# Prologue waits split and reordered, steps moved in layers 0 and 1, paired down projections in layer 3

### What is the reference?

```python
# x: (8, 100, 128), ctx: (8, 1444, 128)
x = x + L0_xattn(ln(x), ctx, mask)    # q and k rms-normed per head of 8
x = x + L0_moe(ln(x))                 # 8 experts, 256 wide, top 2 of 2 of 4 groups
x = x + L1_xattn(ln(x), ctx)          # 16 heads of 64, no mask
x = x + L1_switch_attention(ln(x))    # self attention, 8 heads, 5 experts each, 3 kept:
    # q, k, v = sums over experts of gated x @ Wq, x @ Wk, x @ Wv
    # out = softmax(q k^T / 8) v;  y = sum over kept (h, e) of out[h] @ Wo[e]
x = x + L2_xattn(ln(x), ctx)          # heads of 8, biases
x = x + L2_moe(ln(x))                 # 16 experts, 64 wide, top 4
x = x + L3_xattn(ln(x), ctx, mask1)   # heads of 8, biases, full mask
x = x + L3_moe(ln(x))                 # 8 experts, hidden 192, top 2:
    # h = silu(x @ fc_a[e]) * (x @ fc_g[e]);  y += w[e] * (h @ proj[e])
```

### What does the change do?

The first waits are split: TensorE and ScalarE begin when the identity and the head sums have landed, and what they waited for besides is waited for at the first maximum of scores. The pad row and the experts' weights of layer 0 are loaded later, element 0's query and values earlier. The keys of elements 0 and 1 take banks 6 and 7 in turn. The norm of layer 0's keys comes at later steps, the values of an element in part earlier. The last sum and the output projection of layer 1's switch move into a lane of their own, some steps later. LIFTED has 19 steps where it had 15. Layer 3's down projections are issued in pairs of units, the 128-row matmuls of both first and then their 64-row ones.

```diff
 def key_steps(t):
-    return KEYS_AT.get(t, (0, 0, (1, 4, 7)))[2]
+    return (1, 2, 4) if t < 2 else KEYS_AT.get(t, (0, 0, (1, 4, 7)))[2]
+def key_banks(t):
+    return (6, 7, 6) if t < 2 else (6, 6, 6)
+def norm_steps(t):                      # before: 13 + 2 * ch
+    return (14, 14, 16) if t < 2 else (15, 17, 19)
+def side_at(t):                         # before: STEPS * (t - 1)
+    return STEPS * (t - 1) if t else -2 * STEPS
 def value_steps(t):
-    return (24, 25, 26, 27) if t in (2 * B, 2 * B + 1) else (16, 18, 19, 20)
+    return (24, 25, 26, 27) if t in (2 * B, 2 * B + 1) else (12, 16, 18, 20)
 def value_banks(t):
-    return (6, 7, 6, 7) if t in (2 * B, 2 * B + 1) else (7, 7, 6, 7)
+    return (6, 7, 6, 7) if t in (2 * B, 2 * B + 1) else (6, 7, 7, 7)
-DOWNS = {0: ((39, 6), (50, 7)), 2: ((36, 6), (39, 7), (43, 6), (44, 7)), 3: ((43, 6), (44, 7), (46, 6), (48, 7))}
+DOWNS = {0: ((39, 6), (50, 7)), 2: ((36, 6), (39, 7), (43, 6), (44, 7)), 3: ((43, 6), (43, 7), (46, 6), (46, 7))}
-LIFTED = (0, 1, 2, 30, 31, 32, 33, 40, 41, 42, 43, 44, 45, 46, 47)
+LIFTED = (0, 1, 2, 3, 7, 17, 18, 19, 20, 21, 31, 40, 41, 42, 43, 44, 45, 46, 47)
...
# layer 0's key steps: high 20 -> 22, rest 21 -> 23, middle 27 -> 29, low 28 -> 30, store 37 -> 39
...
             def weights():
-                yield -STEPS
+                yield 8
                 for n in ("wa", "wb", "w2"):
                     load(n, 0, "moe_in0")
                 yield STEPS
+                sp.dma_start(lift[PAD_ROW:PAD_ROW + 1, 1, :], a["padrow"][:, SP_ - CW:SP_]).then_inc(*did("lift_in", by=16))
...
-            for t, n in ((ident, "ident"), (headsum, "headsum"), (gqk, "gqk"), (own_dims, "own_dims")):
-                sp.dma_start(t[...], a[n]).then_inc(*did("const_in", by=16))
+            for t, n in ((ident, "ident"), (headsum, "headsum")):
+                sp.dma_start(t[...], a[n]).then_inc(*did("first_in", by=16))
...
+            for t, n in ((gqk, "gqk"), (own_dims, "own_dims"), (picks, "picks"), (before, "before"), (earlier, "earlier")):
+                sp.dma_start(t[...], a[n]).then_inc(*did("const_in", by=16))
             context(1)
...
-            sp.wait_ge(*seen("pool_setup"))
-            sp.dma_start(lift[PAD_ROW:PAD_ROW + 1, 1, :], a["padrow"][:, SP_ - CW:SP_]).then_inc(*did("const_in", by=16))
...
         def _(pe):
-            pe.wait_ge(*seen("pool_setup"))
-            pe.wait_ge(*seen("const_in"))
+            pe.wait_ge(*seen("first_in"))
             pe.wait_ge(*seen("setup"))
...
-                    else:
+                    elif l == 3 and i % 2 == 0:
+                        ps = [unit(DOWNS[l][i + s][1], "down", p, i + s) for s in (0, 1)]
+                        pe.wait_ge(*seen("hidden", p, downs[i][0]))
+                        for rows in (128, 64):
+                            for n in (0, 1):
+                                for s in (0, 1):
+                                    for q, (m, r, size) in enumerate(downs[i + s][1][n][1]):
+                                        if size == rows:
+                                            mm = pe.matmul(ps[s][0:T, n * D:(n + 1) * D],
+                                                           hm[r:r + rows, (m // 2) % HM, (m % 2) * T:(m % 2 + 1) * T],
+                                                           w["w2", l][r:r + rows, m, :], start=(n == 0 and q == 0),
+                                                           stop=(q == 1), skip_group_check=True)
+                                    if n == 1 and rows == 64:
+                                        mm.then_inc(*filled("down", p, i + s))
+                    elif l != 3:
...
-                yield 53
+            def switch_out(p):
+                yield 58
                 ps = unit(7, "zT", p)
...
-                yield 55
-                ps = unit(6, "y1", p)
+                yield 60
+                ps = unit(7, "y1", p)
...
             def max_scores(t, n):
...
                 if n == 0:
+                    if t == 0:
+                        pe.wait_ge(*seen("pool_setup"))
+                        pe.wait_ge(*seen("const_in"))
...
         def _(act):
-            act.wait_ge(*seen("pool_setup"))
             act.wait_ge(*seen("setup"))
...
         def _(dve):
             V_ = nc.vector
+            V_.memset(eps6[:, :], 1e-6).then_inc(*did("setup"))
+            dve.wait_ge(*seen("first_in"))
+            V_.tensor_copy(identb[:, :], ident[:, :]).then_inc(*did("setup"))
             dve.wait_ge(*seen("const_in"))
-            V_.tensor_copy(identb[:, :], ident[:, :]).then_inc(*did("setup"))
-            V_.memset(eps6[:, :], 1e-6).then_inc(*did("setup"))
...
# the switch's last sum: its two reductions at steps 49 and 50 -> 50 and 52,
# the addition of the two parts at step 51 -> 57, the sum with x at step 56 -> 61
```

More of the change, by code:

```diff
@@ L394, in keys_in @@
                         sp.wait_ge(*seen("mrow_ready"))
+                        sp.wait_ge(*seen("pool_setup"))
                     row = mrow[elem(t):elem(t) + 1, :] if layer(t) == 0 else a["padrow"]
@@ L421, in out_at @@
             def out_at(t):
-                return key_lane(t) + (37 if layer(t) == 0 else 21)
+                return key_lane(t) + (39 if layer(t) == 0 else 21)
             def key_stores():
@@ L496, in _ @@
                 load(n, 0, "weights_in0")
+            for t, n in ((gqk, "gqk"), (own_dims, "own_dims"), (picks, "picks"), (before, "before"), (earlier, "earlier")):
+                sp.dma_start(t[...], a[n]).then_inc(*did("const_in", by=16))
             context(1)
-            for t, n in ((picks, "picks"), (before, "before"), (earlier, "earlier")):
-                sp.dma_start(t[...], a[n]).then_inc(*did("const_in", by=16))
-            sp.wait_ge(*seen("pool_setup"))
-            sp.dma_start(lift[PAD_ROW:PAD_ROW + 1, 1, :], a["padrow"][:, SP_ - CW:SP_]).then_inc(*did("const_in", by=16))
             side = Weave(lane(((0, key_stores()),)), lane(((0, key_loads()),)), lane(((0, contexts()),)), lane(((0, odd_context()),)),
@@ L526, in keys @@
                     cols = slice(ch * CH, (ch + 1) * CH)
-                    yield (21 if l == 0 else 6) + 2 * ch
+                    yield (23 if l == 0 else 6) + 2 * ch
                     pool.wait_ge(*seen("k_high", t, ch))
@@ L531, in keys @@
                     cols = slice(ch * CH, (ch + 1) * CH)
-                    yield (28 if l == 0 else 14) + 2 * ch
+                    yield (30 if l == 0 else 14) + 2 * ch
                     pool.wait_ge(*seen("k_middle", t, ch))
@@ L618, in _ @@
             side = Weave(lane((STEPS * (p + 1), ffn(p)) for p in range(SLOTS)),
-                         lane((STEPS * (t - 1), prepare(t)) for t in range(SLOTS)),
+                         lane((side_at(t), prepare(t)) for t in range(SLOTS)),
                          lane((STEPS * (t - 1), context_bf16(t)) for t in range(B, 2 * B)),
@@ L648, in keys @@
                     yield key_steps(t)[ch]
-                    ps = unit(6, "k", t, ch)
+                    ps = unit(key_banks(t)[ch], "k", t, ch)
                     pe.matmul(ps[:, 0:CH], w["wk", l][:, :], context_of(t)[:, ch * CH:(ch + 1) * CH],
@@ L660, in keys @@
                     for ch in range(NCH):
-                        yield 13 + 2 * ch
-                        ps = unit(6, "k_rms", t, ch)
+                        yield norm_steps(t)[ch]
+                        ps = unit(key_banks(t)[ch], "k_rms", t, ch)
                         pe.wait_ge(*empty("expand"))
@@ L926, in scores @@
                 lifted = l == 1 and not on_vector(s, t)
+                if (s, t) == (B, LIFTED[0]):
+                    pe.wait_ge(*seen("lift_in"))
                 if c == 0 and l != 1 or lifted and (c == 0 or on_vector(s, t - 1)):
@@ L1014, in _ @@
                          lane((STEPS * (p + 1), experts(p)) for p in range(SLOTS) if layer(p) != 1),
-                         lane((STEPS * (t - 1), prepare(t)) for t in range(SLOTS)),
+                         lane((STEPS * (p + 1), switch_out(p)) for p in range(B, 2 * B)),
+                         lane((side_at(t), prepare(t)) for t in range(SLOTS)),
                          lane((key_lane(t), keys(t)) for t in KEYED),
-                         lane((STEPS * (t - 1), values_in(t)) for t in KEYED))
+                         lane((side_at(t), values_in(t)) for t in KEYED))
             for j in range(-2 * STEPS, (SLOTS + 2) * STEPS):
@@ L1089, in keys @@
                         cols = slice(ch * CH, (ch + 1) * CH)
-                        yield 20 + 2 * ch
+                        yield 22 + 2 * ch
                         if ch == 0:
@@ L1095, in keys @@
                     cols = slice(ch * CH, (ch + 1) * CH)
-                    yield (27 if l == 0 else 13) + 2 * ch
+                    yield (29 if l == 0 else 13) + 2 * ch
                     act.wait_ge(*seen("k_rest", t, ch))
@@ L1193, in switch, with switch_out @@
```

(26 more changed lines are left out.)

### Where does the old version spend its time?

One profiled execution on the slowest core, in us unless ns is written; L12 is line 12 of the kernel. 1 busy time (PEld: TensorE's weight loads), 2 busy tenths in 40 slices (PEclk: granted clock), 3 DMA queues, 4 the chain that ended last, 5 costly groups with the idle time before them and its releaser, 6 DMA issues.

```text
span 2551.9 us, 47029 instructions
## 1 busy us (share of the span) xinstructions
PE 2299.0 (90%) x16894; PEld 1428.0 (56%) x16894; DVE 1829.3 (72%) x4390; ACT 1196.7 (47%) x2562; POOL 785.0 (31%) x793
## 2 busy tenths in 40 slices
PE   2889998899999999999999888898888999999898
PEld 0355665666655555555555444565565666666666
DVE  0567777777676777777777666888888877676675
ACT  2475666554333333333333334555666555555453
POOL 3111111103456566565656563211111111111000
PEclk9899999999999999999999999999999999999999
DMA  2452222220011010110111033232223332222210
GB/s 71 117 153 56 62 67 66 67 53 34 6 41 46 21 46 21 46 42 25 54 39 41 21 86 116 70 103 73 68 69 82 84 91 58 73 77 76 56 37 3
DMA packets 55476, 154.08 MB, mean 60 GB/s; under 512 B 12700, under 2 KB 17764, under 8 KB 52684
## 3 DMA queue, kind: packets, MB, share of 16 engines
q1 hardware_dynamic: 55244, 151.06, 20.8%
HBM read 123.76 MB, written 27.06 MB: 59 GB/s over the span
## 4 chain that ended last, share of the span: by engine, by line
PE 67%; DVE 16%; issue 7%; ACT 5%; POOL 3%; DMA 2%; SPq 1%; DVEq 0%; ACTq 0%; POOLq 0%
PE bank L935 9%; PE bank L984 8%; PE bank L889 7%; PE bank L963 7%; DVE mxp L1661 6%; PE bank L942 5%; PE bank L787 4%; PE bank L778 4%; PE bank L821 4%; PE bank L887 3%; PE bank L677 2%; PE bank L650 2%; PE bank L940 2%; PE bank L972 2%; PE bank L665 1%
## 5 line engine op out<-in xcount | busy, mean ns | idle before, releaser
L1218 ACT ACTIVATE P<-bank 128x400 f32<-128x400 f32 x1272 | 627.0, 505 | 813.5 <-PE bank L942 615.3
L1661 DVE TENSOR_REDUCE mxp<-bank 100x1 f32<-100x482 f32 x1152 | 746.4, 655 | 302.1 <-PE bank L889 159.8
L889 PE MATMUL bank<-KS,qreg 97*128 97x482 bf16 x1152 | 439.9, 382 | 80.5 <-DVE mxp L1661 51.7
L616 POOL TENSOR_TENSOR accP<-accP,P 128x400 f32<-128x400 f32 x352 | 366.5, 1041 | 363.6 <-ACT P L1206 262.8
L942 PE MATMUL bank<-qreg,KS 99*128 99x200 bf16 x2304 | 399.3, 255 | 3.3 <-ACT P L1218 1.8
L1206 ACT ACTIVATE P<-P 128x400 f32<-128x400 f32 x264 | 141.5, 536 | 440.6 <-DVE P L1686 429.0
L1657 DVE CUSTOM_DVE_ANT_0 early<-bank,early 100x482 f32<-100x482 f32 x384 | 247.2, 656 | 108.3 <-PE bank L889 101.5
L984 PE MATMUL bank<-P,vreg 128*128 128x400 f32 x768 | 314.2, 505 | 1.5 <-ACT P L1206 1.2
L942 PEld LDWEIGHTS bank<-qreg,KS 99*128 99x128 bf16 x2304 | 220.2, 102 | 168.3 <-issue 44.7
L963 PE MATMUL bank<-P,vreg 128*32 128x300 f32 (+1 forms) x4608 | 280.8, 353 | 3.3
L520 POOL TENSOR_TENSOR rstd_S<-rstd_S,half_power 100x1 f32<-100x1 f32 x32 | 17.6, 551 | 689.5 <-DVE rstd_S L1293 689.4
(11 more groups left out here) (236 smaller groups left out, 3483.0 us busy)
## 6 DMA issues: line engine op xcount, KB each, us to landing
KS<-scratch_k SPq DMA_DIRECT2D x288, 90.4 KB
KS<-scratch_odd SPq DMA_DIRECT2D x288, 90.4 KB
ctxT<-in_ctxT SPq DMA_DIRECT2D x31, 768.0 KB, 4.6
scratch_k<-kpreg SPq DMA_DIRECT2D x12, 1084.5 KB, 5.0
scratch_odd<-kpreg SPq DMA_DIRECT2D x12, 1084.5 KB, 5.0
switch_w<-in_swq SPq DMA_DIRECT2D x8, 1280.0 KB, 5.5
switch_w<-in_swv SPq DMA_DIRECT2D x8, 1280.0 KB, 5.5
vreg<-in_ctxN SPq DMA_DIRECT2D x8, 768.0 KB, 4.2
```

The costliest lines, as they stand in the source:

```text
L616: pool.tensor_tensor(dst, dst, src, ALU.add).then_inc(*did("p_added", s, g, c))
L889: mm = pe.matmul(dst, qreg[0:BIAS_ROW + 1, t % 2, own], KS[0:BIAS_ROW + 1, h // 2, cols], start=True, stop=True)
L1218: act.activation(P[0:CW, n, :], bank[c % 2][0:CW, 0:GW], ACT.Exp).then_inc(*did("exp", s, g, c))
L1661: V_.reduce_max(mxp[:, GH * g + i, ch:ch + 1], src, AX).then_inc(*did("max_chunk", t, n))
```

### What were the times without the change?

| | |
|---|---|
| median of 3 runs | 2567.36 us (2551.17 to 2575.83) |
| profiled execution | 2553.71 us, span 2551.9 us |
| TensorE busy (PE) | 2299.0 us, 90% |
| VectorE (DVE) | 1829.3 us, 72% |
| ScalarE (ACT) | 1196.7 us, 47% |
| GpSimd (POOL) | 785.0 us, 31% |
| TensorE in 760 to 1420 us (layer 1) | 629.35 of 660 us |
| TensorE in 2050 to 2400 us (layer 3) | 329.58 of 350 us |

### What did the forecast say?

TensorE, busy 90% of the span, was taken to bound the kernel nearly everywhere. Prologue -20, layer 0 -16, layer 3 -15 and layer 1 +2 us summed to -49 us: 2518 us from 2567, range 2494 to 2543.

### Faster or slower?

New time over old: 0.9733, so faster.

The kernel takes 2496.5 us (median of 4 runs, 2485.1 to 2501.4) against 2563.0 us before (median of 4, 2551.2 to 2575.8; one run more than in the table of before). The ratio is 0.9733, with a 95% interval of 0.9672 to 0.9794. The profiled execution took 2499.5 us.

What follows compares the result with a forecast made beforehand.

Steps and rivals of the forecast that it cites:

- four terms: The whole forecast: prologue -20 us, layer 0 -16 us, layer 3 -15 us, layer 1 +2 us.
- Layer 1: Layer 1: four more lifted steps per element cost 10.6 us, a third of 27 us waits saved; about 2 us slower.
- The price: Layer 1: 32 added matmuls of 0.33 us each cost TensorE 10.6 us more.
- The worth: Layer 1: VectorE loses 32 additions, so a third of TensorE's 27 us of waits for maxima is won back.
- The prologue: Before the first scores: earlier start, two banks in turn, element 0's values and query moved; 20 us saved.
- Layer 3's pairs: Layer 3's down matmuls: cheaper 64-row and other matmuls save 22 us, 15 us after waits for VectorE return.
- Layer 0's norm: Layer 0: TensorE's 3.2 us wait in each of six elements for the exponent is mostly hidden, 16 us saved.
- with values put between, hides most: Layer 0's keys: norm one step later, with values between, hides most of the 3.2 us wait; 16 us.

### Why was the prediction right in its total and wrong in its parts?

The prediction was 2518 us, in a range of 2494 to 2543, and faster. It came out at 2496.5 us, just inside. The forecast gain was 49 us, the timed one 66 us. Two of its four terms held, one had the wrong sign, and one was too large. That the total lies in the range is luck in part: with layer 1's measured 31.5 us in the sum and the other three terms as forecast, it would have been 2484.5 us, outside. The small gain in layer 0 offset some of it.

**Layer 1 was the step that failed, and it is the main cause of the result.** In layer 1 a step's shift is added by VectorE or, in a lifted step, by one more matmul. The prediction had four more lifted steps in each element cost TensorE 10.6 us and win back 9 us of waits for VectorE's maxima, about 2 us slower. In the trace layer 1 went from 921.3 to 889.8 us, 31.5 us faster, of 54.6 us in the whole span. Two things were wrong.

- The price: a matmul of the shift lasts 333 ns in the trace, but the next one starts 0.17 us after it, as the lines below show, so 32 of them take 5.4 us of TensorE's time. The prediction took the duration. The group's 29.9 us of busy time over its 90 matmuls give the same 0.33 us, since each stands alone between others that overlap it. So busy time over count is what one costs only where matmuls of the same group follow each other; for a single one between others it is the way from its start to the next start.

TensorE in time order in layer 1, before the change:

```profile
929.21 0.33 PE L937 MATMUL bank<-lifts,lift 128*128 128x400 bf16 x1
929.38 0.83 PE L984 MATMUL bank<-P,vreg 128*128 128x400 f32 x2
```

- The worth: the waits for maxima were put at a third back, by fewer additions on VectorE. But the additions were links of a loop. The addition for step 3 stood behind the two 1.53 us reductions of the switch's last sum, ScalarE's exponent waited 5.24 us for it, GpSimd's running sum 3.08 us for the exponent, and VectorE then 2.60 us for GpSimd's part of the same sum. With step 3 alone lifted layer 1 fell by 14.5 us and the 2.60 us wait was gone; with the whole new list alone by 27.2 us, where TensorE's waits for VectorE and ScalarE in front of the switch's projections were gone as well; with the switch's sum alone moved by 15.0 us. Both cut the loop at the same place, so together they give 31.5 us. The sum's move was in the diff and had no term in the prediction.

**The prologue held in its sum.** Forecast 20 us; with the prologue's part alone the kernel took 2545.8 us against 2563.7 us, 17.9 us less by the medians and 21 us by the ratio (13 to 29). In the trace the first exponent came 20.7 us sooner with the whole change. Its terms were the right ones: the start before GpSimd's clearing is over, two banks in turn, and the work of element 0 taken off the stretch. Their sizes did not hold, and the errors cancel. The keys' matmuls began 10.4 us sooner where 13 to 14 us were forecast. The store of the first keys came 8.9 us sooner where 16 to 17 us follow from the terms ahead of it, since the moved values (four groups of 1.8 us) and query now stand in front of the store. From there to the first maxima 12.9 us were won where 8 us were forecast.

**Layer 3's pairs held.** Forecast 22 us by the price of a matmul, cut to 15 us for waits that would return. The price came out as reckoned: 194 ns became 105 ns, which for 32 in an element and eight elements is 23 us. With the pairs alone layer 3 fell by 19.6 us, 15.3 us of it at equal granted clock (487.2 us against 502.5 us in a kernel with layer 3 as before, both at 0.99). The kernel fell by 16.9 us by the medians, by a ratio of 0.9930 (0.9904 to 0.9956), about 18 us. Seven of the eight elements lie in that stretch and are worth 20 us by the price, so an estimated 4 to 5 us came back as waits or elsewhere, for 7 us allowed in all.

**Layer 0's norm was overrated.** Forecast 16 us for a wait of 3.2 us in each element. With those steps alone (later steps for layer 0's keys, the values in part earlier) the ratio was 0.9984 (0.9953 to 1.0014), at most 12 us, and four slots at equal clock gained 1.0 to 1.9 us each. The wait left the norm, but 2.0 us of it in each slot came back in front of the values, because they were put between, and their bank is still being read by ScalarE's logarithm, which comes just ahead of the exponent. The step that failed is "with values put between, hides most".

**Half clock took some back in the profile.** Slots 0 to 2, the first three elements of layer 0, took 13.7 us longer, with the same matmuls, at a granted clock of 0.83 in place of 0.91. It came again with the prologue's part alone (0.85, 12.8 us longer). With the old prologue six profiles gave 178.9 to 195.8 us for these slots, with the new one 202.1 and 203.0 us. That the denser start draws it is likely by these eight and not proved. The prediction had no term for the clock. What it cost in the timed runs stays open, since there the prologue's part alone still gave 18 to 21 us.

The five separate parts multiply to 0.9956 x 0.9922 x 0.9930 x 0.9917 x 0.9984 = 0.9712, beside the 0.9733 of the whole. The two in layer 1 overlap by 42.2 - 31.5 = 10.7 us, or 0.4%, which would make the product about 0.975, so within the intervals nothing is missing.

### What carries over to other kernels?

An instruction on an engine with time to spare can still be the costly one: where two engines wait for each other's results through in-order queues, follow one late instruction through every queue it stands in before pricing it by its duration. Here one addition of 0.57 us in a slot of 115 us, moved to TensorE for 0.17 us, freed some 2.5 us. Before work is put into a gap, ask which buffer it needs, since a wait moved past its neighbour comes back if both use the same bank.

### What did the runs show of the hardware?

Sorting matmuls of 128 and 64 rows of two units, instead of alternating them unit by unit, took a down matmul from 194 to 105 ns, with the same operands and the same count. Alternating, they start 0.19 to 0.20 us apart; in a row of 128-row ones 0.11 us; 64-row ones in opposite halves of the rows start 6 ns apart, a pair every 0.11 us.

The granted clock in the profile starts only with its first record. Before the change that record came at 84 us, and the window from 30 to 60 us shows 1.00, while a projection of 482 columns (f32) lasted 1009 ns there against 567 ns later, at 104 us. At 98.6 us, where the record says 0.50, it lasts 1009 ns too:

```profile
91.00:101.00 10.00, 9.35 (x27) 3.54 (x28) 7.93 (x18) 2.52 (x6) 0.76 (x2) 0.50 0.29 111
```

So the engine was at the lower of its two levels, 1.2 GHz, from its first projection on, at 25.4 us, after it had idled to 22.9 us. After the change the first record came at 20 us, so the two runs' mean clocks (0.973 and 0.959) can't be compared, and matmul durations have to be. The Trainium skill, on the page "TensorE: Matmul & The Clock Gate", section "Part 1: The HAM clock gate", says that the array starts at half its clock and that activity releases it; these durations agree.

Long stretches at half clock come and go between executions of code that is the same there. Slot 4 took 66.7 us before and 74.2 us with the pairs alone and with the list alone, which do not touch it; busy time in that slot before:

```profile
351.00:418.00 67.00, 60.29 (x550) 40.52 (x548) 49.01 (x131) 41.69 (x91) 10.43 (x9) 0.95 0.23 63
```

and with the pairs alone:

```profile
351.00:425.00 74.00, 67.90 (x547) 45.30 (x547) 48.71 (x130) 41.24 (x90) 10.43 (x9) 0.84 0.22 57
```

The same appears after the last exponent: 29.3 us before, at a granted clock of 0.82, and 35.7 us at 0.56 with the list alone, which changes nothing there. So the 34.2 us after the change, at 0.57, need not come from the change. So one profile's slots are compared only where their granted clock agrees.
